# Attention: eight PSUM banks shared out anew between column scores and row scores

## The diff under test

The column halves rotate through four banks (2 to 5) where they had three, and a column half waits for the Exp of the half four before it. The row halves and the odd jobs rotate through two banks (6 and 7) where they had three. The orders of instructions on the engines stay as they are.

```diff
-        row_free = [sem(f"row_free_{i}") for i in range(3)]
+        row_free = [sem(f"row_free_{i}") for i in range(2)]
...
             def row_max(r, half):
                 k = slot["row", r, half]
                 dve.wait_ge(s_ps, 2 * r + half + 1)
-                v.tensor_reduce(mxh[:, r % 24, half:half + 1], ps[:, 5 + k % 3, 0:HALF], AX.X,
-                                ALU.max).then_inc(row_free[k % 3], 1)
+                v.tensor_reduce(mxh[:, r % 24, half:half + 1], ps[:, 6 + k % 2, 0:HALF], AX.X,
+                                ALU.max).then_inc(row_free[k % 2], 1)
...
-                    sc_.activation(pbuf[:, u % NPB, half * HALF:(half + 1) * HALF], ps[:, 2 + (2 * u + half) % 3, 0:HALF],
+                    sc_.activation(pbuf[:, u % NPB, half * HALF:(half + 1) * HALF], ps[:, 2 + (2 * u + half) % 4, 0:HALF],
                                    ACT.Exp).then_inc(p_sb, 1)
...
             def bank_for(k):
 
-                if k >= 3:
-                    pe.wait_ge(row_free[k % 3], k // 3)
-                return 5 + k % 3
+                if k >= 2:
+                    pe.wait_ge(row_free[k % 2], k // 2)
+                return 6 + k % 2
...
                 k = 2 * u + half
-                if k >= 3:
-                    pe.wait_ge(p_sb, k - 2)
-                scores(stackK, stackQ, G, n // 4, n % 4, half, SK + 3, ps[:, 2 + k % 3, 0:HALF]).then_inc(st_ps, 1)
+                if k >= 4:
+                    pe.wait_ge(p_sb, k - 3)
+                scores(stackK, stackQ, G, n // 4, n % 4, half, SK + 3, ps[:, 2 + k % 4, 0:HALF]).then_inc(st_ps, 1)
```

More of the change, by code:

```diff
@@ L482, in load_maxima @@
                 k = slot["max", G]
-                sp.wait_ge(row_free[k % 3], k // 3 + 1)
+                sp.wait_ge(row_free[k % 2], k // 2 + 1)
                 for s in range(4):
@@ L614, in _ @@
                         k = slot["sum", G]
-                        pool.wait_ge(row_free[k % 3], k // 3 + 1)
+                        pool.wait_ge(row_free[k % 2], k // 2 + 1)
                         if G >= 1:
@@ L1036, in invert @@
                     dve.wait_ge(r_wide, G - 1)
-                v.reciprocal(rinv[:, G % 2], ps[:, 5 + k % 3, 0:24]).then_inc(row_free[k % 3], 1)
+                v.reciprocal(rinv[:, G % 2], ps[:, 6 + k % 2, 0:24]).then_inc(row_free[k % 2], 1)
             def row_max(r, half):
@@ L1048, in max_parts @@
                     k = slot["row", 24 * G + 23, half]
-                    dve.wait_ge(row_free[k % 3], k // 3 + 1)
+                    dve.wait_ge(row_free[k % 2], k // 2 + 1)
                 link(v.tensor_tensor(mxv[:], mxh[:, :, 0], mxh[:, :, 1], ALU.max))
@@ L1061, in max_rows @@
                     dve.wait_ge(ld_max, 64 * G)
-                v.tensor_copy(maxrow[:], ps[:, 5 + k % 3].bitcast(BF16)[:, 0:S]).then_inc(row_free[k % 3], 1)
+                v.tensor_copy(maxrow[:], ps[:, 6 + k % 2].bitcast(BF16)[:, 0:S]).then_inc(row_free[k % 2], 1)
             for item in range(EARLY):
@@ L1268, in spread @@
                     act.wait_ge(o_n, G)
-                sc_.copy(rec[:, half * HALF:(half + 1) * HALF], ps[:, 5 + k % 3, 0:HALF]).then_inc(row_free[k % 3], 1)
+                sc_.copy(rec[:, half * HALF:(half + 1) * HALF], ps[:, 6 + k % 2, 0:HALF]).then_inc(row_free[k % 2], 1)
             for n in range(2 * B * AG):
```

## The program it belongs to

```python
def _L1_attn_ref(x, w_qkv, b_qkv, scale, w_proj, b_proj):
    ...
    qkv = (x @ w_qkv + b_qkv).reshape(b, n, 3, h, d)
    q = qkv[:, :, 0]
    k = qkv[:, :, 1]
    v = qkv[:, :, 2]
    attn = jnp.einsum('bihd,bjhd->bhij', q, k) * scale[None, :, None, None]
    if n > 1:
        mask = jnp.zeros((n, n), dtype=bool).at[1:, 1:].set(jnp.eye(n - 1, dtype=bool))
        attn = jnp.where(mask[None, None], -jnp.inf, attn)
    attn = jax.nn.softmax(attn, axis=-1)
    out = jnp.einsum('bhij,bjhd->bihd', attn, v).reshape(b, n, c)
    return out @ w_proj + b_proj
```

## Where the time went without the edit

| | |
|---|---|
| median of the timed runs | 1040.35 us |
| time of the profiled execution | 1043.57 us |
| its span | 1041.8 us |
| PE busy | 881.8 us, 85% |
| DVE busy | 484.9 us, 47% |
| ACT busy | 295.8 us, 28% |
| row maxima, DVE L1042 | x288, 139.7 us, mean 549 ns |
| row and column scores, PE L1603 | x576, 141.2 us, mean 343 ns |
| mask on the diagonal, PE L1606 | x288, 65.5 us, mean 227 ns |
| Exp, ACT L1293 | x288, 119.7 us, mean 498 ns |
| value matmuls, PE L1652 | x1152, 55.6 us, mean 335 ns |

### Profiler output for the unedited kernel

One profiled execution on the slowest core, in us unless ns is written; L12 is line 12 of the kernel. 1 busy time (PEld: TensorE's weight loads), 2 busy tenths in 40 slices (PEclk: granted clock), 3 DMA queues, 4 the chain that ended last, 5 costly groups with the idle time before them and its releaser, 6 DMA issues.

```text
span 1041.8 us, 14953 instructions
## 1 busy us (share of the span) xinstructions
PE 881.8 (85%) x5490; PEld 629.4 (60%) x5491; DVE 484.9 (47%) x1193; ACT 295.8 (28%) x679; POOL 239.6 (23%) x234
## 2 busy tenths in 40 slices
PE   2765798898699999996889999999889629999993
PEld 1153655756477777755535655554632529999993
DVE  6977357231111111155497777771359952222221
ACT  0000344210122222232305666666432002121210
POOL 7771001117000000054310001110212021444442
PEclk9865599589899999988878999999999859999997
DMA  8500860002111111031750321200161022666651
GB/s 191 170 3 1 240 170 0 1 8 76 39 34 34 33 35 34 27 86 42 132 142 2 47 48 22 28 2 2 35 215 50 0 76 82 210 198 203 204 159 14
DMA packets 67241, 80.68 MB, mean 77 GB/s; under 512 B 11743, under 2 KB 57493, under 8 KB 67180
## 3 DMA queue, kind: packets, MB, share of 16 engines
q1 hardware_dynamic: 57580, 67.16, 23.3%
q0 software_dynamic: 9600, 12.69, 5.2%
HBM read 62.61 MB, written 17.10 MB: 77 GB/s over the span
## 4 chain that ended last, share of the span: by engine, by line
PE 62%; DVE 14%; POOL 10%; issue 5%; ACT 3%; DMA 3%; SPq 1%; ACTq 0%; DVEq 0%; POOLq 0%
PE ps L1603 8%; PE ps L1778 6%; PE ps L1519 6%; PE ps L1795 6%; PE ps L1652 5%; PE ps L1500 4%; PE ps L1501 4%; PE ps L1785 3%; POOL arena L565 3%; POOL arena L559 2%; DVE tidx L1097 2%; DVE tval L1096 2%; POOL sorted_x L590 2%; DVE arena L1099 2%; PE ps L1510 2%
## 5 line engine op out<-in xcount | busy, mean ns | idle before, releaser
L1042 DVE TENSOR_REDUCE mxh<-ps 128x1 f32<-128x384 f32 x288 | 139.7, 549 | 37.0 <-PE ps L1603 22.0
L1603 PE MATMUL ps<-arena 99*128 99x384 bf16 (+1 forms) x576 | 141.2, 343 | 13.6 <-DMA arena<-split_rows 4.6
L1293 ACT ACTIVATE arena<-ps 128x384 f32<-128x384 f32 x288 | 119.7, 498 | 90.6 <-PE ps L1606 61.3
L974 DVE COPY arena<-ps 128x768 f32<-128x768 f32 x31 | 29.7, 958 | 160.5 <-PE ps L1510 160.5
L1603 PEld LDWEIGHTS ps<-arena 99*128 99x128 bf16 (+1 forms) x576 | 52.8, 100 | 79.0 <-DVE mxh L1042 20.7
L1778 PE MATMUL ps<-arena 128*128 128x192 f32 x384 | 67.7, 335 | 1.3 <-ACT arena L1318 1.3
L659 POOL DMA_INDIRECT out<-arena,slot_id x32 | 46.1, 1442 | 98.0 <-DVE arena L1134 90.5
L599 POOL DMA_INDIRECT arena<-sorted_y,slots x24 | 23.2, 966 | 196.6 <-DMA sorted_y<-arena 189.7
L1125 DVE TENSOR_TENSOR arena<-arena,ps 128x384 f32<-128x384 f32 x48 | 26.5, 555 | 87.8 <-ACT arena L1324 85.1
L1519 PE MATMUL ps<-arena 128*128 x372 | 65.7, 326 | 1.1 <-DVE arena L974 1.1
L1778 PEld LDWEIGHTS ps<-arena 128*128 128x128 f32 x384 | 65.2, 196 | 1.7 <-ACT arena L1318 1.7
(11 more groups left out here) (307 smaller groups left out, 1484.0 us busy)
## 6 DMA issues: line engine op xcount, KB each, us to landing
arena<-in_expert_head SPq DMA_DIRECT2D x16, 768.0 KB, 4.3
arena<-in_expert_down SPq DMA_DIRECT2D x16, 576.0 KB, 7.3
arena<-split_rows SPq DMA_DIRECT2D x72, 96.0 KB, 3.9
arena<-in_expert_tail SPq DMA_DIRECT2D x16, 384.0 KB, 5.0
arena<-in_down SPq DMA_DIRECT2D x9, 576.0 KB
arena<-in_up SPq DMA_DIRECT2D x9, 384.0 KB
split_rows<-arena SPq DMA_DIRECT2D x6, 576.0 KB, 5.7
sorted_x<-zero SPq DMA_DIRECT2D x1, 2976.0 KB, 16.2
```

Source lines behind the costliest of these rows:

```text
L1042: v.tensor_reduce(mxh[:, r % 24, half:half + 1], ps[:, 5 + k % 3, 0:HALF], AX.X, ALU.max).then_inc(row_free[k % 3], 1)
L1293: sc_.activation(pbuf[:, u % NPB, half * HALF:(half + 1) * HALF], ps[:, 2 + (2 * u + half) % 3, 0:HALF], ACT.Exp).then_inc(p_sb, 1)
L1603: last = mm(o, x[0:rows, G % 3, s, i * P:(i + 1) * P], y[0:rows, G % 3, s, half * HALF:(half + 1) * HALF], start=True, stop=not diag)
```

## Measured

Slower: a run takes 3.4% more time than it did.

The changed kernel takes 1076.11 us (median of 4 runs, 1070.15 to 1081.43) against 1040.38 us: a ratio of 1.0337, 95% interval 1.0289 to 1.0384, some 36 us slower. It is outside the range that was forecast. The profiled execution has a span of 1075.5 us (1077.26 us as timed) against 1041.8 us, +33.7 us. The changed kernel's runs differ by 11 us, those of the kernel before by 1.4 here and by 5.6 and 5.3 in the runs taken beside the experiments. The longer runs have the lower clock: 1070.15 us at a granted clock of 0.895 on average, 1081.43 us at 0.886. A run over 1.5% above the fastest of its kernel is not counted in a ratio.

What follows compares the result with a forecast made beforehand. TensorE, issuing in one order, was taken to set the pace from 560 to 700 us, with free row banks deciding how far it runs ahead of DVE. Terms 15 + 4 + 4 + 1 - 3 = +21 us gave 1061 us, range 1048 to 1071.

Steps and rivals of the forecast that it cites:

- A row bank's cycle: Bursts with both kinds of scores: two banks give 1.01 to 1.03 us a step; 0.62 us a burst, +15 us net.
- Rows alone: Ahead of the column scores, at clock 0.50: a bank's cycle near 1.3 us against 0.97, about +4 us for 15 steps.
- Columns alone with four banks: Last 30 steps, columns only: ACT trails TensorE and four banks let it run on, -3 us.
- The spreads block a row half: Second row half after a spread waits about 1.1 us for ACT's copy, twice in each of five groups: +4 us.
- The maxima: Slots of the maxima in the row banks: +1 us.
- The step that failed: Clock put at 0.50 where rows run alone ahead of the column scores; no term for a lower clock later.
- The other way out: Reductions keep up, row waits stay near today's, four column banks remove ACT waits everywhere: 1034 us; chance of faster 0.06.

## Afterwards

### Why the prediction was wrong

The main cause of the 36 us is that the third bank ("slot") for row scores is gone. TensorE issues row and column scores in one order, so it stops when no row slot is free. The loss lies in the stretch in which rows and columns run together: 152.2 us in the profiled run before, 184.9 after, +32.7. It has 114 steps, or 4.75 groups of 24; a burst is four steps and their value matmuls. The odd jobs are what else used the row slots: the transposed maxima, the sums, and the two spread halves, which ACT copies out behind two Exps. The loss has three shares:

- **The round trip of two slots, 13.6 us.** With row halves alone in two slots and the odd jobs in a bank of their own, 24 steps took 35.60 us against 32.73 before: 4.75 times 2.87 us. The whole stretch took 165.9 us in that run, +13.7.
- **The odd jobs in these slots, 11.2 us.** With everything in the two slots 24 steps take 38.41 us at the same full clock, 2.81 more, in four groups. With the spreads alone moved out it was 36.44 us, so the spreads are 1.97 of it. Of the other 0.84, the burst with the sums shows 0.53 and the one with the maxima 0.31.
- **The clock, by difference 7.9 us.** In the changed kernel the same 24 steps took 38.41 us at a granted clock of 1.00, then 42.30 at 0.88 and 39.44 at 0.96: 4.9 us over the full-clock figure in two groups. The rest of the 7.9 lies in the last part of the stretch (0.83 from 720 to 740 us) and its start, and is argued, not measured apart.

The fourth column bank has no part in the loss: with it taken away again and the two row slots kept, the kernel took 1080.43 us.

Point by point:

- *A row bank's cycle of 1.01 to 1.03 us sets the steps; with two banks each of some 28 bursts grows by 0.62 us, less 2 us, +15 us.* Right: row scores wait 0.3 us for DVE and the steps of a burst are 1.04 us apart. The bursts without odd jobs grew by 0.64 and 0.69 us (4.78 to 5.42 and 5.47), the first of a group by 0.39, those with odd jobs by 0.13 to 0.58 where the jobs had a bank of their own; together 13.6 us. Halving what each reduction reads, in the changed kernel, brought it to 1048.16 us.
- *Rows alone, +4 us, from a cycle near 1.3 us against 0.97 at the low clock.* Right, +3.5 us: the cycle was 1.26 us, and DVE, which had been the limit, fell from 9.71 to 7.81 us busy in 10. Part of it may be the clock, which was also low for longer (0.60 against 0.79 from 530 to 540 us, 0.53 against 0.69 from 550 to 560); that wasn't measured apart.
- *Columns alone with four banks, -3 us.* Right, -3.7 us; with three column banks and two row slots this stretch was back at 35.9 us.
- *The spreads block a row half for 1.1 us, twice in each of five groups, +4 us after overlap.* Mis-sized: 4 x 1.97 = 7.9 us. The wait was foreseen where it is and nearly at its length (1.01 and 0.95 us before matmuls), though in four groups and not five: behind the fifth group's spreads no row scores are left. I took too much of it to overlap. While TensorE waits, DVE runs dry as well (busy for 1.89 us of 4 in such a window), since its next row half is what TensorE can't write.
- *The maxima, +1 us.* About right, 4 x 0.31 = 1.2 us. The sums were put at nothing without a reason, and cost 4 x 0.53 = 2.1 us.
- *The clock.* The step that failed. I counted the low clock only where rows run alone and took the full clock for granted in the middle, as before. It fell there five times in the profiled run, for the 7.9 us above. With the sizes that the runs showed for all other terms, and nothing for the clock, the sum would have been +24.6 us, some 1065 us and inside the range.

The forecast had 15 + 4 + 1 = 20 us for this stretch, and 13.6 + 7.9 + 1.2 + 2.1 + 7.9 = 32.7 came; the stretches at its sides were right. The other way out, reductions that keep up and a time of 1034 us, did not come: weight loads of row scores waited for a reduction 178 times, 62 times before.

What makes the clock fall stays open. Two of the five falls came right behind the two waits of 1 us for the spreads: from 648 to 652 us TensorE was busy for 2.11 of 4 us, and in the next 4 us the clock was 0.50. But the other three came ahead of such waits and right behind the sums, which are twelve matmuls of four columns; in the first and the third group the clock stayed at 1.00 after the waits; and with the spreads moved out it was still 0.95 in two groups of three. With no odd jobs in the slots it was 1.00 in every group of the profiled run, but two other runs of that kernel were 2 and 9 us longer at a lower mean clock (0.896 and 0.892 against 0.904).

The Trainium skill, page "TensorE: Matmul & The Clock Gate", section "A second HAM failure mode: psum-queue depth-cycling", says that frequent short idle times between groups of matmuls, when PSUM banks are cycled, make the clock swing between its two levels and cost throughput. The trace agrees in so far as the clock swung between 0.50 and 1.00 though TensorE never waited for much over 1 us in this stretch. It doesn't show the short waits alone to be enough: with the 0.3 us waits left and the odd jobs moved out, the clock of the profiled run stayed at 1.00.

### What to carry to other kernels

When buffers are shared out anew between two users, write down each user's round trip (write, hand over, read, hand back) and divide by its buffers. The pool whose quotient is over the producer's pace pays: here 1.04 us a step with two row banks (by the same sum 0.69 with three, an estimate) against 0.78 of work. The spare bank for the other user gave 3.7 us.

Jobs that are drained late, such as a copy queued behind others on another engine, shouldn't rotate through a short pool. Here the odd jobs together cost as much at the full clock as the missing bank itself (2.81 and 2.87 us in 24 steps), 1.97 of it for the two copied late, and moving all of them to the idle bank took the kernel from 1080.43 to 1064.92 us.

And where a change adds waits to a busy TensorE, don't take today's clock for granted: leave room in the range for a lower one. Here it cost 7.9 us of 32.7, and which waits bring it down was not found.

### What had not been expected of the hardware

- The same 24 steps, with the same instructions, took 38.41, 42.30 and 39.44 us in one execution as the granted clock was 1.00, 0.88 and 0.96, and the kernel's runs spread over 11 us where those of the kernel before spread over 1.4 to 5.6.
- Three of five falls of the clock in the middle stretch came right behind the sums: TensorE counts as busy there (3.65 us of 4 from 680 to 684 us), with twelve matmuls of four columns. The kernel before has the same matmuls and stayed at 1.00.
- More matmuls held the clock up (four runs at 0.898 to 0.902 against 0.883 to 0.892) and still gained nothing: one of 384 columns before most of the row halves, and four more before each of the two that wait for a spread, cost 1.43 us in 24 steps, although in 24 steps of the changed kernel weight loads of scores had waited 7.6 us, in 27 places, for reductions.
